# Self-attention with group norm on one core: scores computed with keys on partitions, row maxima replaced by rough maxima found one head ahead

### What does this kernel compute?

```python
def _L0_conv_ref(x, in_proj_w, in_proj_b, out_proj_w, out_proj_b):
    ...
    xs = x.reshape(b, c, s).transpose(0, 2, 1)          # b=8, s=1024, c=768
    qkv = xs @ in_proj_w.T + in_proj_b
    q, k, v = jnp.split(qkv, 3, axis=-1)
    ...
    scores = jnp.einsum('bhqd,bhkd->bhqk', q, k) / jnp.sqrt(jnp.float32(D_HEAD))
    attn = jax.nn.softmax(scores, axis=-1)
    out = jnp.einsum('bhqk,bhkd->bhqd', attn, v)
    out = out.transpose(0, 2, 1, 3).reshape(b, s, c)
    out = out @ out_proj_w.T + out_proj_b
    ...
x = x + _L0_conv_ref(_gn(x), ...)
```

### Which lines change?

- Scores are computed with 128 keys on the partitions and 1024 queries along the free axis, so the exponential comes out as the moving operand of the value matmuls, and no transposes of p are made. The values are the stationary operand.
- The maximum that is subtracted is no longer that of the exact scores. For the next head, TensorE computes eight tiles of scores of 128 queries with the high part of the keys only, in one bank `ps_m`, at most two in a step (`MAXES`); VectorE takes their row maxima, negated. They go to DRAM and come back as one row, `qb[D:D + 1]`, that enters the scores as a 65th row of the contraction.
- p is not normalised. ScalarE takes the exponential without an accumulator, and p's high part; VectorE takes the low part, both operands from SBUF; GpSimd adds the tiles of a head into `sums`. At the end of a head eight one-column matmuls give the denominators; their reciprocals go through DRAM and come back spread over the partitions, and VectorE multiplies the head's output with them.
- The scores have one PSUM bank instead of two, the projection chains have two instead of one. The chains, loads and stores stand in another order.

```diff
+    MAXES = {2: (0,), 3: (1, 2), 4: (3, 4), 5: (5, 6), 6: (7,)}
+    LAG = 2
...
         # SyncE
+            def turn_max(hd):
+
+                sp.wait_ge(max_done, KT * (hd + 1))
+                sp.dma_start(max_dram[hd % 2], nmx[:, hd % 2, :]).then_inc(max_out, 16)
+                sp.wait_ge(max_out, 16 * (hd + 1))
+                sp.dma_start(qb[D:D + 1, hd % 2, :].bitcast(F32), max_dram[hd % 2].rearrange("(o p) t -> o (p t)", o=1)).then_inc(max_in, 16)
+
+            def spread_rcp(hd):
+
+                sp.wait_ge(den_inv, hd + 1)
+                sp.dma_start(inv_dram[hd % 2], dinv[:, hd % 2, :]).then_inc(inv_out, 16)
+                sp.wait_ge(inv_out, 16 * (hd + 1))
+                row = inv_dram[hd % 2].rearrange("(o p) t -> o (p t)", o=1).broadcast_to([D, S])
+                first = D * (hd % 2)
+                sp.dma_start(rcp[first:first + D, :, :].rearrange("p i s -> p (i s)"), row).then_inc(rcp_in, 16)
...
+                    load_unit(w2, 3 * ((n + 2) % PAIRS) + 2, w2_in)
+                if b and not tail:
+                    store(1, outs[1])
+                if n + 1 < N:
+                    turn_max(2 * n + 2)
...
         # GpSimd
-                if 1 <= s <= TILES:
-                    pool.wait_ge(p_inv, s)
-                    k = (s - 1) % 4
-                    t = p_f[:, (s - 1) % PF, :]
-                    nc.gpsimd.tensor_scalar(t, t, rcp[:, k:k + 1], None, ALU.mult).then_inc(p_norm, 1)
+                if s % KT:
+                    pool.wait_ge(p_exp, s + 1)
+                    if s % KT == 1:
+                        wait(pool, den_done, s // KT)
+                    else:
+                        pool.wait_ge(p_sum, added(s) - 1)
+                    nc.gpsimd.tensor_tensor(sums[:], p_f[:, (s - 1) % 2, :] if s % KT == 1 else sums[:], p_f[:, s % 2, :],
+                                            ALU.add).then_inc(p_sum, 1)
...
         # ScalarE
-                    nc.scalar.activation(p_f[:, s % PF, :], ps_s[s % 2][:], ACT.Exp, bias=nmx[:, s % 4:s % 4 + 1],
-                                         accum_out=rs[:, s % 4:s % 4 + 1]).then_inc(p_exp, 1)
+                    act.wait_ge(scores, s + 1)
+                    wait(act, p_lo, s - 1)
+                    wait(act, p_sum, added(s - 1 if s % KT == 2 else s - 2))
+                    nc.scalar.activation(p_f[:, s % 2, :], ps_s[:], ACT.Exp).then_inc(p_exp, 1)
+                    act.wait_ge(p_exp, s + 1)
+                    wait(act, pv, s - 2)
+                    nc.scalar.activation(ph[:, s % PH, :], p_f[:, s % 2, :], ACT.Copy).then_inc(p_hi, 1)
...
         # VectorE
+            def maximum(hd, m, bank):
+                dve.wait_ge(max_ready, KT * hd + m + 1)
+                nc.vector.tensor_reduce(nmx[:, hd % 2, m:m + 1], bank[:], AX_X, ALU.max, negate=True).then_inc(max_done, 1)
...
+                if 1 <= s <= TILES:
+                    dve.wait_ge(p_hi, s)
+                    wait(dve, pv, s - 2)
+                    nc.vector.tensor_tensor(pl[:, (s - 1) % 2, :], p_f[:, (s - 1) % 2, :], ph[:, (s - 1) % PH, :].bitcast(F32),
+                                            ALU.subtract).then_inc(p_lo, 1)
+                maxes = MAXES.get(t, ()) if hd + 1 < HEADS else ()
+                if maxes:
+                    maximum(hd + 1, maxes[0], ps_m)
+                if len(maxes) > 1:
+                    maximum(hd + 1, maxes[1], ps_m)
+                first = D * ((hd - 1) % 2)
+                o_rows = o_n[first:first + D, :, :].rearrange("p i s -> p (i s)")
+                if hd and t == 1:
+                    dve.wait_ge(bot, hd)
+                    nc.vector.tensor_tensor(o_rows, ps_o[first:first + D, :], o_rows, ALU.add).then_inc(o_added, 1)
+                if hd and t == 4:
+                    dve.wait_ge(rcp_in, 16 * hd)
+                    dve.wait_ge(o_added, hd)
+                    nc.vector.tensor_tensor(o_rows, o_rows, rcp[first:first + D, :, :].rearrange("p i s -> p (i s)"),
+                                            ALU.mult).then_inc(o_norm, 1)
...
         # TensorE
+            def max_tile(hd, m, bank):
+
+                n, h = divmod(hd, 2)
+                if m == 0:
+                    pe.wait_ge(qk_read, nth["qk", n, h, 1])
+                    pe.wait_ge(qk_dup, 2 * nth["qk", n, h, 1])
+                for i in range(NH):
+                    last = nc.tensor.matmul(bank[:, half_of(i)], qa[:, h, m::KT], ka[:, h, half_of(i)], start=True, stop=True)
+                last.then_inc(max_ready, 1)
+
+            def next_max(hd, m):
+                pe.wait_ge(max_done, KT * hd + m)
+                max_tile(hd, m, ps_m)
...
+            def values(u):
+                n, h, t = u // STEPS, u // KT % 2, u % KT
+                pe.wait_ge(p_hi, u + 1)
+                ...
+                for i in range(NH):
+                    nc.tensor.matmul(ps_o[:, half_of(i)], v[:, n % 2, t, h, :], ph[:, u % PH, half_of(i)], start=(t == 0), stop=False)
+                pe.wait_ge(p_lo, u + 1)
+                for i in range(NH):
+                    last = nc.tensor.matmul(ps_o[:, half_of(i)], v[:, n % 2, t, h, :], pl[:, u % 2, half_of(i)], start=False,
+                                            stop=(t == KT - 1))
+                last.then_inc(pv, 1)
...
+                if s < TILES:
+                    wait(pe, p_exp, s)
+                    if t == 0:
+                        pe.wait_ge(max_in, 16 * (hd + 1))
                     rows = slice(t * P, (t + 1) * P)
                     for i in range(NH):
-                        nc.tensor.matmul(ps_s[s % 2][:, half_of(i)], qa[:, h, rows], ka[:, h, half_of(i)], start=True, stop=False)
+                        nc.tensor.matmul(ps_s[:, half_of(i)], ka[:, h, rows], qa[:, h, half_of(i)], start=True, stop=False)
                     for i in range(NH):
-                        last = nc.tensor.matmul(ps_s[s % 2][:, half_of(i)], qa[:, h, rows], kl[:, h, half_of(i)],
+                        last = nc.tensor.matmul(ps_s[:, half_of(i)], kb[0:D + 1, h, rows], qb[0:D + 1, h, half_of(i)],
                                                 start=False, stop=True)
                     last.then_inc(scores, 1)
...
-                    for k in range(KT):
-                        last = nc.tensor.transpose(ps_t[:, k * P:(k + 1) * P], p_f[:, u % PF, k * P:(k + 1) * P], ident[:])
-                    last.then_inc(p_turned, 1)
...
+                if t == 2:
+                    ...
+                    if c:
+                        run_chain(c, js)
+                    if maxes:
+                        next_max(hd + 1, maxes[0])
+                    values(s - LAG)
+                else:
+                    if maxes:
+                        next_max(hd + 1, maxes[0])
+                    if s >= LAG:
+                        values(s - LAG)
+                    if c:
+                        run_chain(c, js[0:1])
+                    if len(maxes) > 1:
+                        next_max(hd + 1, maxes[1])
+                    if c:
+                        run_chain(c, js[1:])
+                if hd and t == 0:
+
+                    chain_read([a for a in ends if bank_of[a] == 1 and ends[a] < s][-1])
+                    wait(pe, den_inv, hd - 1)
+                    pe.wait_ge(p_sum, (KT - 1) * hd)
+                    for m in range(KT):
+                        last = nc.tensor.matmul(ps_c[1][:, m:m + 1], sums[:, m::KT], ones[:], start=True, stop=True)
+                    last.then_inc(den_done, 1)
...
```

More of the change, by code:

```diff
@@ L47, in half_of @@
         return slice(i * HALF, (i + 1) * HALF)
-    chains = [("qk", 0, 0, 0), ("qk", 0, 0, 1), ("v", 0, 0, 0), ("v", 0, 0, 1)]
     slots = {}
+    chains = [("qk", 0, 0, 0), ("qk", 0, 0, 1), ("v", 0, 0, 0), ("v", 0, 0, 1), ("qk", 0, 1, 0)]
     for n in range(N):
         b, pair = divmod(n, PAIRS)
[L55 to L59, removed]
+        outs = [("out", b - 1, *divmod(2 * pair + e, CT)) if b else None for e in range(2)]
+        vs = [("v", n + 1, 0, i) if n + 1 < N else None for i in range(2)]
+        mid, late = (outs, vs) if pair == PAIRS - 1 else (vs, outs)
+        more = n + 1 < N
+        slots[n] = [("qk", n, 1, 1), *mid, more and ("qk", n + 1, 0, 0) or None, more and ("qk", n + 1, 0, 1) or None, *late,
+                    more and ("qk", n + 1, 1, 0) or None]
+        chains += [c for c in slots[n] if c]
@@ L60, in conv_attention_kernel @@
     chains += [("out", B - 1, *divmod(c, CT)) for c in range(OUTS)]
     number = {c: k for k, c in enumerate(chains)}
-    units = [("qk", 0, 0), ("v", 0, 0), ("qk", 0, 1)]
+    bank_of = {c: (0, 1, 0, 1, 1)[k] for k, c in enumerate(chains[0:5])}
+    ends = {c: -1 for c in chains[0:5]}
+    for n in range(N):
+        for e, c in enumerate(slots[n]):
+            if c:
+                bank_of[c] = e % 2
+                ends[c] = STEPS * n + 2 * e + 1
+    nth = {}
+    for kind in ("qk", "v", "out"):
```

(239 more changed lines are left out.)

481 lines of the change are left out of this document (184 added, 297 removed).

### What did one profiled run look like?

One profiled execution on the slowest core, in us unless ns is written; L12 is line 12 of the kernel. 1 busy time (PEld: TensorE's weight loads), 2 busy tenths in 40 slices (PEclk: granted clock), 3 DMA queues, 4 the chain that ended last, 5 costly groups with the idle time before them and its releaser, 6 DMA issues.

```text
span 3914.5 us, 58823 instructions
## 1 busy us (share of the span) xinstructions
PE 3794.2 (97%) x22688; PEld 3315.4 (85%) x22688; DVE 2644.7 (68%) x3247; ACT 2307.1 (59%) x3250; POOL 2435.5 (62%) x1073
## 2 busy tenths in 40 slices
PE   6998899999999999999999999999999999999998
PEld 5887788888888888888888888888888888888887
DVE  6777666766666666767666666667666666666663
ACT  5666665656555565655655556655565555655552
POOL 3666566665666656666566665666656666666663
PEclk9999899999999999999999999999999999999999
DMA  3222322323223232232322324232232323322225
GB/s 110 88 82 98 117 76 86 123 97 121 76 97 127 81 129 90 84 130 79 122 95 95 114 79 140 87 108 97 101 115 95 114 79 105 124 84 103 81 69 192
DMA packets 175028, 400.27 MB, mean 102 GB/s; under 512 B 18976, under 2 KB 28320, under 8 KB 174752
## 3 DMA queue, kind: packets, MB, share of 16 engines
q1 hardware_dynamic: 174752, 396.51, 29.3%
HBM read 302.07 MB, written 94.37 MB: 101 GB/s over the span
## 4 chain that ended last, share of the span: by engine, by line
PE 89%; DVE 3%; ACT 3%; issue 2%; DMA 1%; SPq 1%; POOL 0%; ACTq 0%; DVEq 0%
PE ps_c L728 30%; PE ps_t L810 16%; PE ps_o L828 9%; PE ps_o L823 8%; PE ps_s L793 8%; PE ps_s L791 8%; PE ps_c L747 8%; PE ps_s L800 1%; DVE nmx L638 1%; DMA xs<-x_dram 1%; PE ps_s L766 1%; ACT xh L478 1%; DVE xl L574 1%; ACT work L531 0%; ACT xs L467 0%
## 5 line engine op out<-in xcount | busy, mean ns | idle before, releaser
L440 POOL TENSOR_SCALAR work<-work,rcp 128x1024 f32<-128x1024 f32 x768 | 2186.1, 2851 | 570.5 <-DVE rcp L656 552.2
L526 ACT ACTIVATE ph<-ps_t 128x1024 fp32r<-128x1024 f32 x768 | 788.6, 1027 | 1035.9 <-PE ps_t L810 1035.5
L638 DVE TENSOR_REDUCE nmx<-ps_s 128x1 f32<-128x1024 f32 x768 | 938.9, 1223 | 505.2 <-PE ps_s L793 495.1
L652 DVE TENSOR_TENSOR pl<-ps_t,ph 128x1024 fp32r<-128x1024 f32 x768 | 939.6, 1223 | 364.6 <-ACT ph L526 358.6
L531 ACT ACTIVATE work<-ps_s,nmx 128x1024 f32<-128x1024 f32 x768 | 855.2, 1114 | 190.5 <-DVE nmx L638 190.4
L810 PE MATMUL ps_t<-ident,work 128*128 128x128 f32 x6144 | 802.1, 274 | 50.1 <-DVE pl L652 29.7
L810 PEld LDWEIGHTS ps_t<-ident,work 128*128 128x128 f32 x6144 | 715.5, 141 | 155.0 <-POOL work L440 41.1
L417 POOL CAST ka<-ka 64x512 fp32r<-64x512 f32 x192 | 119.0, 620 | 692.3 <-ACT ka L487 692.3
L823 PE MATMUL ps_o<-ph,v 128*128 128x256 f32 x3072 | 464.2, 294 | 30.7 <-DVE work L675 16.6
L793 PE MATMUL ps_s<-kl,qa 128*128 128x512 f32 x1536 | 480.0, 394 | 0.0
L791 PE MATMUL ps_s<-ka,qa 128*128 128x512 f32 x1536 | 478.7, 393 | 0.4 <-DVE v L645 0.4
(11 more groups left out here) (126 smaller groups left out, 3952.7 us busy)
## 6 DMA issues: line engine op xcount, KB each, us to landing
w_h<-wo_hi_scratch SPq DMA_DIRECT2D x86, 384.0 KB, 3.2
w_l<-wo_lo_scratch SPq DMA_DIRECT2D x86, 384.0 KB, 3.9
wqk_h<-w_hi_scratch SPq DMA_DIRECT2D x84, 384.0 KB, 3.0
wqk_l<-w_lo_scratch SPq DMA_DIRECT2D x84, 384.0 KB, 3.6
o_scratch<-oh SPq DMA_DIRECT2D x96, 256.0 KB, 2.0
o_scratch<-ol SPq DMA_DIRECT2D x96, 256.0 KB, 2.4
work<-x_dram SPq DMA_DIRECT2D x88, 256.0 KB, 4.9
out_dram<-work SPq DMA_DIRECT2D x88, 256.0 KB, 2.2
```

Source lines behind the costliest of these rows:

```text
L440: nc.gpsimd.tensor_scalar(t, t, rcp[:, k:k + 1], None, ALU.mult).then_inc(p_norm, 1)
L526: nc.scalar.activation(ph[:, u // 2 % 2, :, u % 2 * P:(u % 2 + 1) * P], ps_t[:].rearrange("p (t q) -> p t q", q=P), ACT.Copy).then_inc(p_h ...
L638: nc.vector.tensor_reduce(nmx[:, s % 4:s % 4 + 1], ps_s[s % 2][:], AX_X, ALU.max, negate=True).then_inc(max_done, 1)
L652: nc.vector.tensor_tensor(pl[:, u // 2 % 2, :, cols], ps_t[:].rearrange("p (t q) -> p t q", q=P), ph[:, u // 2 % 2, :, cols].bitcast(F32), ...
```

### What were the times without the change?

| | before |
|---|---|
| time, median of 3 (range) | 3918.08 us (3914.22 to 3924.83) |
| the profiled execution: time / span | 3916.29 us / 3914.5 us |
| granted TensorE clock, mean | 0.99 of full |
| busy share: TensorE matmuls, VectorE, GpSimd, ScalarE | 97%, 68%, 62%, 59% |
| chain that ended last, TensorE's share | 89% |
| mean busy share of the DMA engines | 29.3% |

### What did the forecast say?

TensorE was taken as the bound: 3.8 us a head saved, less 1.2 for denominators, net 2.5 or some 240 us over 96 heads, much of it taken by new waits (135 to 250 us); expected 3850 us, range 3710 to 4010.

### Faster or slower?

Slower: a run takes 14.9% more time than it did.

| | before | after |
|---|---|---|
| time, median of 4 (range) | 3918.61 us (3914.22 to 3924.83) | 4503.1 us (4493.98 to 4515.23) |
| ratio after / before, 95% interval | | 1.1492 (1.146 to 1.1524) |
| span of the profiled execution | 3914.5 us | 4492.2 us |
| granted TensorE clock, mean | 0.990 | 0.929 |
| busy: TensorE matmuls, VectorE, GpSimd, ScalarE | 3794, 2645, 2436, 2307 us | 4199, 2896, 2168, 2249 us |

What follows compares the result with a forecast made beforehand.

Steps and rivals of the forecast that it cites:

- eight one-column matmuls a head, estimated at 1.2 us, a little over eight transposes: Denominators at the end of a head on TensorE: claimed to give back 1.2 us a head of the saving.
- VectorE's hand-over: Three steps of eight: TensorE's second maximum waits for VectorE's low part and first maximum, 1.4 to 2.6 us a head.
- the estimate of 1.3 to 1.9: VectorE's subtraction for p's low part, 1024 columns with both operands in SBUF: 1.3 to 1.9 us.
- The saving on TensorE: Each step without transposes and old value matmuls: 4.81 to about 4.34 us, 3.8 us less for a head of eight.
- 240 us less: TensorE's net saving after the denominators, before new waits: 2.5 us a head, some 240 us over 96 heads.
- The rival, the maxima's way through DRAM: Maxima's transfers queue behind loads before the next head; TensorE waits 1 to 2 us more a head, about 4000 us; slower 0.32.
- the side that had a chance of 0.32: The outcome that the changed kernel is slower than before, given 0.32 against faster 0.58 and the same 0.10.

### Why was the prediction wrong?

**The main cause: the denominators read their weights with a stride.** The kernel went from 3919 to 4503 us, and 308 us of the 585 come from one detail of the new code: the stationary operand of the denominator matmuls is `sums[:, m::KT]`, every eighth float32 column. With 128 neighbouring columns instead, and nothing else changed (each query is then divided by another's denominator), the kernel took 4195 us, in a single run. A weight load took 0.34 us with the stride and 0.19 without. The denominators are not split as the other operands are but stay float32, and the 768 float32 matmuls are recorded as 1536 loads and 1536 one-column matmuls, behind which the loads are only partly hidden: from the starts of TensorE's instructions, the denominators took 346 us with the stride (1536 instructions of 0.225 us) and 166 without (0.108 us).

**The clock, which the prediction did not have at all.** The mean granted clock fell from 0.990 to 0.929; a loss of 7.1% of 4492 us is 319 us, against about 40 us before. With the stride of the denominators gone it is 0.977, a loss of 96 us. In and behind the 3.58 us row of sixteen one-column instructions that the eight denominator matmuls of a head make, TensorE was partly at 1.2 GHz (a clock of 0.64 on average in the step behind it, which took 6.06 us); behind the same row in 1.70 us it was at 2.4 GHz, and that step took 4.00 us. In the busy share none of this is seen: TensorE counts as busy for all 3.60 us of the row, and the slow matmuls count as busy too. With the denominators put one behind each matmul of a chain, the step behind them still had a clock of 0.81 and the kernel took 4464 us, so breaking up the row did not help much. What in these instructions lowers the clock was not separated further: with the stride gone, the loads are shorter and the row is too.

**How the 308 us come about.** Between the two profiled spans lie 299 us: 180 less of the denominators' own time and 223 less lost to the clock (23 of it counted in both), against 65 more in which TensorE is not busy (358 against 293 us) and a remainder of 16 that these figures don't divide. Part of the gain on TensorE is taken back in steps 2 and 3 of a head (counted from 0), which went from 5.05 and 6.08 to 5.66 and 6.38 us: there TensorE waits for the new q and k and for VectorE's maxima. With seven of eight denominator matmuls left out altogether the kernel still took 4063 us.

**The step that failed: "eight one-column matmuls a head, estimated at 1.2 us, a little over eight transposes".** It measured 3.58 us, 2.4 us a head or 229 us more than was put into the sum, and the slower clock behind it stood in the sum at nothing. A transpose had the right price for one instruction on neighbouring columns (0.87 / 8 = 0.109 us, against 0.108 measured for the denominators without a stride). What the estimate missed is that there are sixteen instructions, and that the stride doubles the time of each, to 0.225 us. The trace before had a row that shows the first, the matmul with the group means, also float32 and of one column, on neighbouring columns (kernel before, L695):

```profile
L695 PEld LDWEIGHTS ps_s<-mv,gmean x16: 187/189/337, 17.8 to 3307.5; 128*128 128x128 f32 x16
L695 PE MATMUL ps_s<-mv,gmean x16: 166/250/373, 17.8 to 3307.5; 128*128 128x1 f32 x16
```

It runs as two instructions for each matmul (16 records for 8 images) with a load of 0.19 us, and so gives the doubling, though not the stride. Sixteen instructions at the price of a transpose would have given 1.7 us a head.

**What else the sum lacked.** Without the stride the kernel still took 4195 us, above the range that ended at 4010. In images 1 to 6 a head of the kernel after took 45.5 us, where the prediction's terms give 37.9 (eight steps of 4.34, denominators 1.2, the hand-over of the maxima 2.0 as the middle of its range). Of the 7.6 us between, the denominators are 2.4, the slow step behind them 2.2 (6.06 us, where its 17 matmuls need 3.91), the hand-over above its middle 1.0, step 2 0.7 and step 0 0.5. Steps 2 and 0 wait for things that had no term in the sum: the new q and k in step 2, the low part of the new v and the row of maxima in step 0. The rest, under 1 us, lies in steps 6 and 7 and in rounding.

**VectorE's hand-over: right in its mechanism, its size at the upper end or above.** TensorE's second maximum of a step was to wait until VectorE had taken p's low part and then the first maximum. The prediction put it at 1.4 to 2.6 us a head, 135 to 250 us (its three waits of 0.5 to 1 us add up to a little more, 1.5 to 3). With VectorE reducing half of each tile, TensorE's work unchanged, the kernel took 4280 us, 223 us less; with the strides gone, the same edit took 222 us (4164 to 3942 us). By the steps themselves, the three with two maxima took 17.48 us where their 63 matmuls need 14.49, 3.0 us a head; the halved reduction brings them to 15.52 us, so 1.0 us a head of it stays. The chain of waits shows it as foretold: in one head VectorE's low part ends at 2334.40 us and the first maximum at 2335.55, and TensorE's second maximum starts at 2335.59. The low part with both operands in SBUF took 1.55 us on average, as in the estimate of 1.3 to 1.9, but unevenly: 1.31 beside no addition of GpSimd and 1.92 beside one.

**The saving on TensorE: right by the step, not reached in the sum.** The transposes gone, a step was to go from 4.81 to about 4.34 us. A step without maxima (17 matmuls of 512 columns, 0.23 us each) went down to 3.91 us at its shortest, and one with two maxima (21) to 4.82 us once both strides and half of the reduction were gone. But that kernel as a whole still takes 3942 us, 0.5% more than before, and not 240 us less. Steps 2 and 3 take 5.51 and 5.68 us there where the matmuls need 4.37 and 4.83, 2 us a head or 190 us; named in the waits of the whole kernel are the copies and low parts of the new q and k that the first maximum of a head needs (67 us, 40 of it GpSimd's), and VectorE's maxima (75 us). What else holds these two steps was not tried.

**The rival, the maxima's way through DRAM: wrong.** The slower time was to come from the scores of the next head waiting for their row of maxima, 1 to 2 us a head. TensorE waited for that transfer for 24 us in the whole kernel after, and for VectorE's maxima for 177 (us in total, times, longest):

```profile
PE ps_m L893 <- DVE nmx L734: 177.4, 216, 4.0
...
PE ps_s L962 <- DMA qb<-max_scratch: 24.0, 14, 7.4
```

So the time ended on the side that had a chance of 0.32, for a reason that the prediction did not name.

**In sum,** of the 585 us: the denominators' stride 308 us, half of VectorE's reduction in the hand-over 222, the stride of the maxima 31 (4195 to 4164 us, two single runs), and a rest of 24 us that stays when all three are taken away, in which the saving of the steps, the denominators that are left and the waits of steps 2 and 3 nearly balance.

### What carries over to other kernels?

Price a small matmul by its weight load, which such a matmul hides only in part (0.225 us for each instruction with a load of 0.34, 0.108 with one of 0.19): count its instructions (a float32 one was two here), look at the stride of its stationary operand, and find a row with the same type and width rather than the nearest one in the code. Ask what the engine will do to its own clock: behind a row of one-column matmuls of 3.6 us the next step took 2.1 us longer than behind the same row in 1.7 us (6.06 against 4.00), and the busy share hides both. Where an engine has been the only bound, part of a gain on it can be taken back by the next one in single steps (here 0.9 us a head in steps 2 and 3), so lay out the fullest steps and not the average.

### What did the runs show of the hardware?

A load of 128 by 128 four-byte weights took 0.19 us from neighbouring columns and 0.33 us from every eighth, for float32 (0.192 and 0.335 median) and float32r alike: the rough maxima's loads took 0.324 us with the stride and 0.189 without, in the kernel after and then with both strides gone:

```profile
L893 PEld LDWEIGHTS ps_m<-ka,qa x1528: 312/324/349, 43.2 to 4385.7; 128*128 128x128 f32 x191
```

```profile
L893 PEld LDWEIGHTS ps_m<-ka,qa x1528: 186/189/338, 42.9 to 4057.7; 128*128 128x128 f32 x191
```

Under matmuls of 512 columns most of that is hidden: taking the stride from the maxima as well gave only 31 us. The Trainium skill, Advanced Engine Details and Errata, section SBUF Cachelines, says that SBUF has lines of 16 bytes and that accesses which go to a different line each time pay a penalty; every eighth float32 is 32 bytes on, and the trace agrees, with a factor of 1.7. No other stride was run, so where the penalty begins is not shown.

The granted clock fell in or behind sixteen one-column instructions in 3.58 us, at which the engine counted as busy without a break: in 94 of the 96 heads, before the next step was over. With the same sixteen in 1.70 us it did so in one of 96. Spread through a chain of 512-column matmuls, the same instructions with the stride still left the next step at 0.81.

VectorE's subtraction of 128 by 1024 float32 with both operands in SBUF took 1.31 us on average where no addition of GpSimd ran beside it, and 1.92 where one did for more than 0.3 of its time.
